# A message-passing layer on one core: 35 dense batches in periods of 46 tiles, edges counted on TensorE from one-hots read as bfloat16

## The diff under test

The chunks become (6, 5, 5) x 2, so that a period has 32 gathered tiles (ticks) and 14 dense ones, 46 in all. With 1661 tiles that makes 35 periods (3430 applies, 1470 builds, 490 dense tiles), 219 chunks and 15 last tiles; 1107 tiles are gathered by GpSimd where 1121 were. VectorE's sum of the one-hots is gone: at the start of a chunk TensorE multiplies a bfloat16 matrix of ones with each tile's one-hot, of which it reads the high half of each float32 as bfloat16. The dense counts are kept and turned in bfloat16 too. A chunk is added by VectorE a tick later, the dense sum, its placing and its adding are each a tick later, selections are made three ticks ahead of their build instead of two, in seven buffers instead of six, and the applies of a period begin a tick later.

```diff
-CHS = (6, 5) * 3
+CHS = (6, 5, 5) * 2
-NSEL = 6
+NSEL = 7
@@ start of a node tile
-            start[t] = begins(r + 1) + 5 + i * (9 if len(fresh) > 2 else 14)
+            start[t] = begins(r + 1) + 6 + i * (9 if len(fresh) > 2 else 14)
@@ def applies_at(p):
-        if 0 <= r < NP and o >= 2:
-            i, n = o - 2, TICKS - 2
+        if 0 <= r < NP and o >= 3:
+            i, n = o - 3, TICKS - 3
@@ buffers
-        hot_sum = sb("hot_sum", [P, 4, WIN])
+        hot_b = gh[:, 4 * CH * D:4 * CH * (D + WIN)].bitcast(BF16).rearrange(
+            "p (s c w k) -> p s c w k", s=4, c=CH, k=2)[:, :, :, :, 1]
+        ones_b = sb("ones_b", [P, P], BF16)
-        d_sum = sb("d_sum", [DCOL, 2 * D])
+        d_sum = sb("d_sum", [DCOL, D])
+        d_cnt = sb("d_cnt", [DCOL, D], BF16)
         spot = sb("spot", [DCOL, P])
+        spot_b = spot[:, :].bitcast(BF16).rearrange("p (n k) -> p n k", k=2)[:, :, 1]
@@ TensorE
             def begin_chunk(s):
-                pe.wait_ge(hot_ready, s + 1)
+                pe.wait_ge(hot_made, s + 1)
                 if s >= 2:
                     pe.wait_ge(sums_set, added["chunk", s - 2])
-                nc.tensor.matmul(psC[s % 2], ones[:, :], hot_sum[:, s % 4, :], start=True, stop=True)
+                n = chunk_tiles(s)
+                for k in range(n):
+                    nc.tensor.matmul(psC[s % 2], ones_b[:, :], hot_b[:, s % 4, k, :], start=k == 0, stop=k == n - 1)
...
-                nc.tensor.matmul(pD, d_sum[:, 0:D], spot[:, :], start=True, stop=True)
-                nc.tensor.matmul(pDc, d_sum[:, D:2 * D], spot[:, :], start=True, stop=True).then_inc(d_turned, 1)
+                nc.tensor.matmul(pD, d_sum[:, :], spot[:, :], start=True, stop=True)
+                nc.tensor.matmul(pDc, d_cnt[:, :], spot_b, start=True, stop=True).then_inc(d_turned, 1)
...
-                        if p == combine_tick(r) + 2:
+                        if p == combine_tick(r) + 3:
                             place(r)
@@ VectorE
-            def ready_counts(s):
-                dve.wait_ge(hot_made, s + 1)
-                nc.vector.tensor_reduce(hot_sum[:, s % 4, :], hot[:, s % 4, 0:chunk_tiles(s), :].rearrange("p k w -> p w k"),
-                                        AX.X, ALU.add).then_inc(hot_ready, 1)
...
-                nc.vector.tensor_copy(d_sum[:, D:2 * D], psD[:, 3 * D:3 * D + 1].broadcast_to([DCOL, D])).then_inc(d_summed, 1)
+                nc.vector.tensor_copy(d_cnt[:, :], psD[:, 3 * D:3 * D + 1].broadcast_to([DCOL, D])).then_inc(d_summed, 1)
...
-                for p in range(-1, TICKS_ALL):
+                for p in range(-2, TICKS_ALL):
-                        if k == 0 and s:
+                        if k == 1 and s:
                             add_chunk(s - 1)
-                            if p == combine_tick(r):
+                            if p == combine_tick(r) + 1:
                                 sum_dense(r)
-                            if p == combine_tick(r) + 3:
+                            if p == combine_tick(r) + 4:
                                 add_dense(r)
                                 shift(r)
-                        if k == 2 and s + 2 < NS:
-                            ready_counts(s + 2)
-                    for b in build_at.get(p + 2, ()):
+                    for b in build_at.get(p + 3, ()):
                         ready_block(b)
```

More of the change, by code:

```diff
@@ L364, in gnn_kernel @@
         gathers_begun = sem("gathers_begun")
-        hot_made, hot_ready, chunk_used = sem("hot_made"), sem("hot_ready"), sem("chunk_used")
+        hot_made, chunk_used = sem("hot_made"), sem("chunk_used")
         sums_set = sem("sums_set")
@@ L993, in _ @@
                 act.wait_ge(g_sum, ET)
+                act.wait_ge(sums_set, 1)
                 def one_node(t, q, n):
@@ L1004, in _ @@
         def _(dve):
+            nc.vector.memset(ones_b[:, :], 1.0)
             nc.vector.memset(ones[:, :], 1.0).then_inc(consts, 1)
@@ L1340, in _ @@
                     ready_hot(s)
-                    ready_counts(s)
                 part_sources()
```

## What the kernel has to compute

```python
h = relu(layernorm(x))                                  # 12500 x 128
msg = relu(h[src] @ W1a.T) @ W1b.T                      # 212500 edges
sums = segment_sum(msg, dst)
cnt = segment_sum(ones, dst)
agg = layer_norm(sums / maximum(cnt, 1), ln1_g, ln1_b)
fx = layer_norm(h + (h - agg) * w, ln2_g, ln2_b)
out = x + relu(concat([fx, agg]) @ W2a.T) @ W2b.T
```

## Baseline

| | |
|---|---|
| time, median of 3 runs | 1548.59 us (1546.78 to 1550.94) |
| profiled execution, its own time | 1552.69 us |
| span of the profiled execution | 1550.6 us |
| PE busy | 1403.8 us (91%), 9509 matmuls |
| PE weight loads busy | 1064.4 us (69%) |
| DVE busy | 1216.6 us (78%) |
| ACT busy | 1070.5 us (69%) |
| POOL busy | 1165.2 us (75%) |
| PE, of 200 us from 800 to 1000 us | 194.96 us busy, clock 1.00 |
| DVE, of the same 200 us | 161.37 us busy |
| PE weight loads of L681 waiting for a gather, 500 to 1400 us | 39.6 us, 75 times |
| the same, 200 to 400 us | not among the waits listed |
| chain that ended last | POOL 57%, issue 19%, PE 13%, DVE 8% |

### One profiled run, no edit

How to read it: one execution, slowest core, us unless ns; L and a number is a source line. 1 busy time by engine, 2 the same in 40 slices (tenths; PEclk the granted TensorE clock), 3 DMA queues, 4 the chain that set the end, 5 groups by cost and what they waited for, 6 DMA issues and landing times.

```text
span 1550.6 us, 35594 instructions
## 1 busy us (share of the span) xinstructions
PE 1403.8 (91%) x9509; PEld 1064.4 (69%) x9509; DVE 1216.6 (78%) x4759; ACT 1070.5 (69%) x2625; POOL 1165.2 (75%) x1195
## 2 busy tenths in 40 slices
PE   3643899999999999999999999999999999999987
PEld 3632677777777677677767777677767777677655
DVE  5879788888888888788878888788878888787743
ACT  3926777777777777677767777777767777677623
POOL 7768777777777777777777777777777777777774
PEclk7965799999999999999999999999999999999995
DMA  8831122222222222222222222222222222222221
GB/s 215 221 92 43 45 56 67 63 62 61 62 64 60 63 64 63 60 64 64 62 60 63 63 62 64 56 64 64 63 59 65 62 64 63 60 64 62 62 66 40
DMA packets 97866, 107.64 MB, mean 69 GB/s; under 512 B 24710, under 2 KB 78714, under 8 KB 97674
## 3 DMA queue, kind: packets, MB, share of 16 engines
q0 software_dynamic: 37920, 77.74, 19.5%
q1 hardware_dynamic: 59754, 27.67, 6.4%
HBM read 92.50 MB, written 12.82 MB: 68 GB/s over the span
## 4 chain that ended last, share of the span: by engine, by line
POOL 57%; issue 19%; PE 13%; DVE 8%; ACT 1%; DMA 1%; DVEq 1%; SPq 0%; ACTq 0%; POOLq 0%
POOL gh L528 57%; PE ps L703 5%; PE ps L692 2%; PE ps L681 2%; PE ps L599 1%; DVE blocks L1165 1%; DVE ones_hot L1217 1%; DVE mem L1204 1%; DVE mem L1200 1%; ACT blocks L866 1%; PE ps L590 0%; DVE st L1136 0%; DVE hot_sum L1230 0%; DMA gh<-in_src_dram 0%; DVE gh L1224 0%
## 5 line engine op out<-in xcount | busy, mean ns | idle before, releaser
L528 POOL DMA_INDIRECT gh<-messages,idx x1121 | 1101.5, 983 | 346.1 <-issue 340.4
L866 ACT CAST blocks<-ps 128x396 f32 (+1 forms) x1428 | 720.7, 505 | 309.2 <-PE ps L692 215.3
L703 PE MATMUL ps<-mem,blocks 128*128 128x385 bf16 x3332 | 720.1, 327 | 0.0
L681 PEld LDWEIGHTS ps<-gh 128*128 128x128 f32 x2370 | 410.3, 196 | 116.5 <-DMA gh<-messages,idx 66.4
L692 PE MATMUL ps<-ones_hot 128*128 128x396 bf16 (+1 forms) x1428 | 439.3, 333 | 37.9 <-ACT blocks L866 20.3
L681 PE MATMUL ps<-gh 128*128 128x64 f32 x2370 | 427.0, 264 | 29.4 <-DMA gh<-messages,idx 26.8
L1217 DVE TENSOR_SCALAR ones_hot<-iota_r,key 128x396 bf16<-128x396 f16 (+1 forms) x1428 | 445.7, 331 | 0.8 <-issue 0.4
L703 PEld LDWEIGHTS ps<-mem,blocks 128*128 128x128 bf16 x3332 | 325.0, 98 | 166.7 <-issue 0.5
L692 PEld LDWEIGHTS ps<-ones_hot 128*128 128x128 bf16 x1428 | 161.1, 114 | 78.6 <-issue 35.5
L1230 DVE TENSOR_REDUCE hot_sum<-gh 128x64 f32<-128x384 f32 x215 | 160.0, 744 | 0.2
L1238 DVE TENSOR_TENSOR nodes<-nodes,ps 128x128 f32 x215 | 61.7, 287 | 104.7 <-PE ps L681 68.2
(11 more groups left out here) (199 smaller groups left out, 1566.5 us busy)
## 6 DMA issues: line engine op xcount, KB each, us to landing
gh<-messages,idx POOLq DMA_INDIRECT x1121, 3.0
nodes<-in_x_dram SPq DMA_DIRECT2D x95, 64.0 KB
out_dram<-nodes SPq DMA_DIRECT2D x95, 64.0 KB
mem<-in_x_dram SPq DMA_DIRECT2D x13, 448.0 KB
messages<-mem SPq DMA_DIRECT2D x12, 448.0 KB, 3.5
messages<-blocks SPq DMA_DIRECT2D x2, 448.0 KB, 3.0
mem<-in_x_dram,idx POOLq DMA_INDIRECT x54
gh<-in_src_dram SPq DMA_DIRECT2D x1, 768.0 KB
```

The lines of the kernel that those rows point to most:

```text
L528: return nc.gpsimd.indirect_dma_start(out=gat[:, s % 4, k * D:(k + 1) * D], out_offset=None, in_=table, in_offset=bass.IndirectOffsetOnAxi ...
L681: last = nc.tensor.matmul(psS[s % 2], gat[:, s % 4, k * D:(k + 1) * D], hot[:, s % 4, k, :], start=k == 0, stop=k == n - 1)
L703: last = nc.tensor.matmul(psD, A[:, hi, 0:DCOL], parts[:, hi, 0:3 * D + 1], start=hi == 0, stop=hi == NT - 1)
L866: nc.scalar.copy(A[:, hi0:hi1, ds(at, DWIN)], psA[b % 2][:, 0:n].rearrange("p (i c) -> p i c", c=DWIN)).then_inc(taken, 1)
```

## A guess before measuring

The prediction took GpSimd's gathers to bound the kernel, with TensorE close behind. 1548.6 us, less 18 for 14 gathers, plus 5 given back for TensorE-limited periods and backlog, made 1536 us, range 1525 to 1557.

## Timing with the edit

Run time went up by 0.59%.

| | before | after |
|---|---|---|
| time, median | 1548.5 us (4 runs) | 1557.96 us (1556.59 to 1558.91, 4 runs) |
| ratio to before | | 1.0059, 95% interval 1.0042 to 1.0077 |
| profiled execution, its own time | 1552.69 us | 1556.59 us |
| its span | 1550.6 us | 1554.5 us |
| DVE busy | 1216.6 us (78%) | 1098.2 us (71%) |

What follows compares the result with a forecast made beforehand.

Steps and rivals of the forecast that it cites:

- the gathers set the pace before: On GpSimd, 1121 gathers, one per 1.29 us with issue, limit the kernel before; almost nothing else makes GpSimd wait.
- 14 fewer are worth 18 us: On GpSimd, 14 gathers taken away at 1.29 us each save 18 us, if TensorE keeps up.
- its delay and its backlog together give back 5 us only: Of the 18 us, 5 us go back to periods limited by TensorE and to its backlog after the last batch.
- I expect TensorE to stall less on one-hots, by 1 to 2 us a period: VectorE drops six 744 ns reductions a period and selections start earlier, so TensorE waits 1 to 2 us less a period.
- The count matmuls on TensorE: 32 bfloat16 count matmuls a period at 0.06 to 0.085 us each add 1.9 to 2.7 us on TensorE.
- The backlog that I feared for the last stage: After the last batch TensorE's backlog has 15 tiles instead of 27 to drain in; shares the 5 us given back.
- The way that I named to the other side: Count matmuls cost 0.11 us, stalls stay, TensorE adds 0.8 us a period, 28 us: near 1560 us; slower by over 0.3%: 0.21.

## Afterwards

### Why the prediction was wrong

The change packs 35 periods of 46 tiles where there were 34 of 47, and takes 14 gathers away. I had forecast 1536 us from 1548.6; it took 1557.96 us, slower by 0.6%.

In the words used below, a tick is the work around one gathered tile, and a period has 32 of them (33 before). A build is a matmul on a selection that VectorE made, and ScalarE copies its result; an apply is one of the 98 matmuls of a period that use these copies.

That the gathers set the pace before, and that 14 fewer are worth 18 us while they do, was right. With ScalarE's copies cut to half their columns the changed kernel is limited by the gathers again, and its last gather ends 17.0 us sooner than in the kernel before.

That TensorE would keep up, so that its delay and its backlog together give back 5 us only, was wrong, and this is the main cause of the measured time. In the middle of the run a period takes 39.1 us where its 30 gathers need 38.0 (38.8 us in the mean of all 35), and the last gather ends at 1529.2 us, 13.9 us later than with ScalarE's copies cut. In the traces the terms add up: 1550.6 us before, 17.0 less for the gathers, 13.9 more because TensorE limits, 7.0 more behind the last gather, 1554.5 us. Where I had 5 us for the last two terms they took 20.9. The step that failed is "I expect TensorE to stall less on one-hots, by 1 to 2 us a period": the waits in front of its builds went from 1.3 to 2.7 us a period. I had taken VectorE's busy time for the reason of these waits; it fell by 118 us, and they doubled. They come from order and spacing. The builds are placed by TICKS // 3, which leaves two of 32 ticks empty where it filled all 33: spreading them evenly, one line, gave 1546.2 us, 12 us less. And three ticks without applies at the start of a period leave the builds to ScalarE, 0.70 us from copy to copy: with its copy 144 ns shorter the changed kernel took 1539.0 us, 19 us less. Leaving out a tenth of TensorE's applies gave 15 us, about a quarter of the work taken away; the rest turned into waits, most of them for builds. So it is TensorE's queue that limits, the sum of its matmuls and its waits, and the waits are made by ScalarE and VectorE.

The count matmuls on TensorE were mis-sized: I had 0.06 to 0.085 us each, they take 0.03, so that with the tile that is gone TensorE has by these terms about 0.3 us less to do in a period, and not 0.7 to 1.5 more (all its matmuls at their floor went from 35.5 to 34.5 us). The error was to my disfavour and did not decide. The Trainium skill, TensorE: Matmul & The Clock Gate, in "Back-to-back issue gap", gives the gap of an isolated warm matmul as N / 2.4 + 2.5 ns, 29 ns for 64 columns; the trace agrees, with 0.18 us for six. The same section says that in a stream of weight loads and matmuls this formula under-counts at small N; here, where each of the six loads the same weights again, it did not.

The backlog that I feared for the last stage was the wrong thing in the right place: what runs behind the last gather took 18.3 us before and 25.3 us after, not by TensorE's backlog but by the fifth tile of nodes, which waits for one of four sets of buffers until 7 ticks after the last edge tile. It is 24.8 us even where ScalarE's copies are cut and the gathers limit, 24.8 to 29.1 us in every run with 35 periods, and 18.7 us in the one with 34. That the buffers are the cause is read from the schedule and the traces, and was not tried by a run.

The way that I named to the other side, TensorE limiting every period by 0.8 us more than allowed for, came about in its size, and its time of 1560 us lay near the result. Its reason did not: I had put it on count matmuls of 0.11 us, which took 0.03, so that the nearness is chance.

The shifts by a tick are on balance not to blame. With 34 periods of 47 tiles and all other edits the kernel took 1547.8 us, a ratio of 0.9997 to before, and with the dense sum and the applies a tick earlier again the changed kernel took 1582.1 us: VectorE then waits 1.65 us a period for the last apply, with the next selections behind that wait, TensorE waits longer for them, and its granted clock falls 12 times to 0.50 behind such waits, which makes most of the 24 us. In the kernels before and after the clock is full from 171 to 1505 us, so it has no part in what their periods cost.

What stays open is how the 2.7 us split between VectorE and ScalarE, which wait for each other in order of ticks: even builds brought the wait at tick 15 from 0.74 to 0.31 us and shorter copies brought it to 0.25, so that their gains overlap there. No run has both.

### What to carry to other kernels

When the engine that limits gets less to do, look at the second one not by its busy share but by its cost from start to start plus its waits, here 34.5 + 4.3 us against 38.0 us of gathers; one hole of 0.74 us is 2% of a period. In an unrolled schedule recheck every integer division when the length of a period changes. And count what still has to run behind the last transfer: a shorter last stage uncovers it.

### What the runs showed of the hardware

A bfloat16 matmul of 64 columns with its own 128x128 weight load (the same weights each time) goes every 29 ns at the full clock, while a float32 one of the same shape took about 90 ns (22.1 us for 244, from start to start), two for each product: six bfloat16 ones cost TensorE no more than one float32 product.

Waits of TensorE can cost more than their length. With the dense sum and the applies a tick earlier it was busy 1.95 us of the 3.6 us from 710.4 to 714.0 us, and from 714.0 to 717.4 us its granted clock was 0.50. Of the periods 4 to 31 the 19 with a wait of 1.6 to 1.8 us for builds at tick 2 saw 10 falls, the 9 with a wait of about 0.5 us none. What decides between the 10 and the other 9 stays open.

TensorE's busy time fell from 1403.8 to 1398.5 us while it became the engine that limits. The Trainium skill, Perfetto Trace Analysis, in "Identifying the Most-Contended Engine", says that the busy time of matmuls is not a good measure of how close TensorE is to its peak, since pipelined instructions look smaller in the trace; the rows agree. One of the two measures that it names instead is the busy share of weight loads; here that went down too, from 69% to 67%, and neither shows the waits that decided.
